# One 128x512 copy out of the attention sums moved from VectorE to ScalarE, and one split moved by a step, in a post-layernorm transformer block

## The chip, the cores and the metric

The kernel runs on one core of one Trainium2 chip. The metric is the device time of one launch in microseconds, over the whole program. Lower is better. The kernel before was run three times; its median is 903.82 us, from 902.37 to 905.44.

## The reference

One transformer block over 16 batches of 512 tokens with 128 features, all in float32:

```python
x = _layernorm(x + attn(x))      # 16 heads of 8 features, causal, softmax
x = _layernorm(x + ffn(x))       # weights of +1/-1 from booleans

# attn
qkv = x @ c_attn_w + c_attn_b
scores = q @ k.T / sqrt(8);  mask above the diagonal;  a = softmax(scores)
a[head 0, 1, 2] *= 1.6 on one third of the queries' tokens each, then renormalised
out = (a @ v) @ c_proj_w + c_proj_b

# ffn
h = s0 * (concat([x, -x]) @ pm1(k0));  h = relu(h) * 2      # 128 -> 512
h = s1 * (h @ pm1(k1));                h = relu(h) * 2      # 512 -> 512
h = s2 * (h @ pm1(k2))                                      # 512 -> 128
```

The kernel keeps float32 accuracy in the feed-forward part by splitting each activation into a part rounded to the matmul's type (`x1_hi`, `h_hi`) and the rest (`x1_lo`, `h_lo`), and multiplying both.

## The kernel before

**Loop.** Every engine has its own program, and all of them walk the same schedule: iteration n belongs to the attention of batch n, and has four groups g of four heads, each with ten steps t. A place in it is written (g, t). In iteration n other batches have their turn at fixed places: the projection, the first layernorm and the first feed-forward layer of batch n - 1, the second and third layer of batch n - 2, the query and key products of batch n + 2. The table `PLACES` (line 46) gives for each of these the step at which TensorE fills one of two PSUM banks `bank_ps`, and the step at which ScalarE or VectorE empties it. The order of each engine's instructions is exactly that of this table; nothing is reordered at run time. Iteration 16, which has no attention of its own, uses a second table.

**What stands in a step.** TensorE (function `iteration` of the tensor block) issues in each step first the scores of a coming batch from which row maxima are taken (`max_scores`, L959, into a ring of three PSUM buffers `max_ps`), then the scores of batch n (`scores`, L983, into two PSUM buffers `score_ps`), then at steps 1, 3 and 7 the sums of attention weights times values (`sums`, L1018, into the one PSUM buffer `av_ps`), then the bank of that step. ScalarE takes the exponential of each `score_ps` (L651). VectorE takes the row maxima (`take_max`, L779). GpSimd masks the exponentials and computes most of the low parts.

**The sums.** `av_ps` collects two groups of heads, g = 0 and 1 or g = 2 and 3, and is then copied to `avT[:, 0]` or `avT[:, 1]`. The first pair is complete after the sums at (2, 7) and is copied by VectorE at (2, 9), in `first_sums_out` (L823 to L827). The second is copied by ScalarE at (0, 8) of the next iteration, in `sums_out` (L654 to L656). TensorE's next sums into `av_ps`, at (3, 1), wait for the copy (`av_out`, L1002). `avT` is read again by TensorE at (1, 1).

**From the first layernorm to the feed-forward part.** TensorE transposes the normalised batch n - 1 at (2, 5) (`x1T`). ScalarE reads that bank twice at (2, 5): into `x1_hi` (L662) and into `full` (L643). VectorE subtracts the two into `x1_lo` (`low_part`, L865); its step is `SPLIT_STEPS["x1T"]`. At (2, 8) TensorE begins the first layer of the feed-forward part with `ffn0_0`; it waits for `x1_lo` ahead of its first matmul (L1044). `ffn0_1` follows at (2, 9), `ffn0_2` at (3, 0), `ffn0_3` at (3, 1), and each is read twice by ScalarE, at (2, 8), (2, 9), (3, 1) and (3, 3). The second layer begins with `ffn1_0` at (3, 5) on TensorE. It goes into the bank that `ffn0_3` has filled, so it waits until ScalarE has read that one.

Which row maxima VectorE takes in a step is set by `max_steps` (L311): one in most steps, none at (2, 1), (2, 2) and (2, 7). At (2, 6) it takes the maxima of two blocks, of 384 and of 128 columns.

Of the kernel before, what the change touches and what calls it, by code (L numbers as in the profile page):

```python
# [32 lines left out]
ACT = mybir.ActivationFunctionType  # L33
# [54 lines left out]
FFN2_STEPS = ((0, 6), (0, 6), (0, 6), (0, 6))  # L88
FFN2_STEPS_OF_END = ((1, 3), (1, 3), (1, 3), (1, 5))

SPLIT_STEPS = {"x1T": (2, 5), "ffn0_0": (2, 9), "ffn0_1": (3, 0), "ffn0_2": (3, 2), "ffn0_3": (3, 3),
              "ffn1_0": (3, 7), "ffn1_1": (3, 9), "ffn1_2": (0, 3), "ffn1_3": (0, 4)}
LAST_SPLIT_OF_END = (1, 3)

# [15 lines left out]
COPIES_IN_FRONT = 6  # L110

SUM_STEPS = ((1, 3, 7, 7), (1, 3, 7, 7), (1, 3, 7, 7), (1, 3, 7, 7))
SUMS_OUT = (0, 8)
SUMS_OUT_BY_DVE = (2, 9)


class At:
# [19 lines left out]
def block_kernel(nc, x, w_qkv, b_qkv, w_proj, b_proj, k0, k1, k2, s0, s1, s2, out):  # L137
# [7 lines left out]
    G = 4  # L145
# [10 lines left out]
    def live(b):  # L156
        return 0 <= b.c < B
# [19 lines left out]
    def use_of(b, what):  # L177

        return use(b + -BATCH_OF[what], what)

    with ExitStack() as ctx:
        def sb(name, shape, dt=F32):
            return ctx.enter_context(nc.sbuf_tensor(name, shape, dt))
# [7 lines left out]
        av_ps = ctx.enter_context(nc.psum_tensor("av_ps", [P, S], F32))  # L191
# [34 lines left out]
        avT = sb("avT", [P, 2, S])  # L226
# [52 lines left out]
        summed = sem("summed")  # L279
        av_out = sem("av_out")  # L280
# [24 lines left out]
        def wait_full(eng, u):  # L305
            eng.wait_ge(bank_full[u[0]], u[1])
# [31 lines left out]
        def split_step_of(n, what):  # L338
            return LAST_SPLIT_OF_END if behind_attention(n) and what == "ffn1_3" else SPLIT_STEPS[what]

# [288 lines left out]
        @block.scalar  # L629
        def _(act):  # L630
            for i in range(2):
                for half in range(2):
                    start = D * i + 64 * half
                    with nc.allow_non_contiguous_dma(reason="64 words"):
                        nc.scalar.dma_start(bqk[64 * half:64 * half + 64, i:i + 1],
                                     b_qkv[start:start + 64].rearrange("(h r) -> r h", r=R)).then_inc(bqk_loaded, 16)
            act.wait_ge(consts_ready, 1)
            nc.scalar.activation(exp_one[:], ident[0:1, 0:1], ACT.Exp)
            act.wait_ge(bqk_loaded, 16 * 4)

            def take(u, out_ap, func, **kw):
                wait_full(act, u)
                nc.scalar.activation(out_ap, bank_ps[:, u[0], :], func, **kw).then_inc(bank_free[u[0]], 1)  # L643

            def exp(n, g, t):
                act.wait_ge(scored, n.times(G * STEPS, STEPS * g + t + 1))
                if n.c == 0 and g == 0 and t == 0:
                    act.wait_ge(setup_step, 9)
                if t == 0 and not (n.c * G + g < 2):
                    act.wait_ge(summed, n.times(G, g - 1))  # L650
                nc.scalar.activation(e[g % 2][:, t, :], score_ps[:, t % 2, :], ACT.Exp,  # L651
                                     scale=SCALE).then_inc(exped, 1)

            def sums_out(b):  # L654
                act.wait_ge(summed, b.times(G, 4))
                nc.scalar.activation(avT[:, 1, :], av_ps[:], ACT.Copy).then_inc(av_out, 1)  # L656

            def activation_out(b, k, what, func, **kw):
                hi = x1_hi[:] if what == "x1T" else h_hi[int(what[3])][:, int(what[5]), :]
                u = use_of(b, what)  # L660
                wait_full(act, u)
                nc.scalar.activation(hi, bank_ps[:, u[0], :], func, **kw)  # L662
                if b.c * 9 + k >= 2:
                    act.wait_ge(split_ready, b.times(9, k - 1))
                take(use_of(b, what), full[:, full_slot(b, k), :], func, **kw)

            def rowmax_rows(b, half):

                wait_free(act, use_of(b, f"rowmax{half}"))
                nc.scalar.dma_start(stack[b.parity][MAX_ROW:ALL_ROWS, HALF * half:HALF * half + HALF, 0, :],  # L670
                                    rowmaxT[:]).then_inc(rowmax_in[half], 16)

            def iteration(n):
                for g in range(G):
                    for t in range(STEPS):
                        if live(n):
                            exp(n, g, t)
                        if (g, t) == NEGMAX_ROWS[0] and live(n + 1):
                            rowmax_rows(n + 1, 0)
                        if (g, t) == NEGMAX_ROWS[1] and live(n):  # L680
                            rowmax_rows(n, 1)
                        if (g, t) == SUMS_OUT and live(n + -1):
                            sums_out(n + -1)
                        for what, d, _, step in places(n):
                            b = n + d
                            if step != (g, t) or not live(b):
                                continue
                            if what[:4] == "ffn1":
                                activation_out(b, 5 + int(what[5]), what, ACT.Relu, scale=scales2[:, 1:2])
                            if what == "xT":  # L690
                                if live(b + -2):
                                    wait_full(act, use_of(b + -2, "v"))
                                take(use_of(b, what), xT[b.parity][:], ACT.Copy)
                            if what in ("q", "k"):
                                i = "qk".index(what)
                                if i == 0 and b.c > 0:
                                    act.wait_ge(split_step, b.times(3))
                                if i == 0 and b.c > 1:
                                    for half in range(2):
                                        wait_stacked(act, b + -2, half)  # L700
                                u = use_of(b, what)
                                wait_full(act, u)
                                nc.scalar.activation(parts[b.parity][:, 3 * i, :], bank_ps[:, u[0], :], ACT.Identity,
                                                     bias=bqk[:, i:i + 1])
                                take(u, qk[:, i, :], ACT.Identity, bias=bqk[:, i:i + 1])
                            if what == "ffn2T":
                                take(use_of(b, what), attnT[:], ACT.Identity, scale=scales2[:, 2:3])
                            if what == "attnT":
                                take(use_of(b, what), attnT[:], ACT.Copy)
                            if what == "x1T":  # L710
                                activation_out(b, 0, what, ACT.Copy)
                            if what[:4] == "ffn0":
                                activation_out(b, 1 + int(what[5]), what, ACT.Relu, scale=scales[:, 0:1])
                        if (g, t) == MIDDLE_STEP and n.c == FIRST:
                            act.wait_ge(first_rest, 1)
                            nc.scalar.activation(parts[0][:, 1, :], qk[:, 0, :], ACT.Copy).then_inc(first_middle, 1)
                            act.wait_ge(split_step, 1)
                            nc.scalar.activation(parts[0][:, 4, :], qk[:, 1, :], ACT.Copy).then_inc(split_step, 1)
                        elif (g, t) == MIDDLE_STEP and live(n + 2):
                            act.wait_ge(split_step, (n + 2).times(3, 1))  # L720
                            nc.scalar.activation(parts[n.parity][:, 1:5:3, :], qk[:], ACT.Copy).then_inc(split_step, 1)  # L721

            run(iteration)


        @block.vector
        def _(dve):
# [92 lines left out]
                                        mult[:, :, 1:2].unsqueeze(3).broadcast_to([P, T, 1, R]),  # L820
                                        ALU.mult).then_inc(v_ready, 1)

            def first_sums_out(b):  # L823
                dve.wait_ge(summed, b.times(G, 2))
                if b.c > 0:
                    wait_full(dve, use_of(b + -1, "tok_1"))
                nc.vector.tensor_copy(avT[:, 0, :], av_ps[:]).then_inc(av_out, 1)  # L827

            def normalise(b, k):

                u = use_of(b, f"tok_{k}")
# [36 lines left out]
            def iteration(n):  # L868
                for g in range(G):
                    for t in range(STEPS):  # L870
                        for b, quarter, step in max_steps(n, g, t):
                            take_max(b, quarter, step)
                        for what, d, _, step in places(n):
                            b = n + d
# [23 lines left out]
                        for what in SPLIT_STEPS:  # L898
                            b = n + BATCH_OF[what]
# [5 lines left out]
                            elif split_by_dve(b, what):  # L905
# [2 lines left out]
                                if not last_batch(b):  # L908
                                    dve.wait_ge(split_ready, b.times(9, 8))
                                low_part(b, 1 + FT * layer + m, h_hi[layer][:, m, :], h_lo[layer][:, m, :])  # L910
                        if (g, t) == SUMS_OUT_BY_DVE and live(n):
                            first_sums_out(n)
                        ln_stats, ln_var = LN_STATS, LN_VAR
                        if behind_attention(n):
                            ln_stats, ln_var = LN_STATS_OF_END, LN_VAR_OF_END
# [242 lines left out]
```

## Time and profile before

| | |
|---|---|
| median of three runs | 903.82 us |
| the profiled execution's own time | 902.37 us |
| its span, first to last instruction | 899.9 us |
| busy in the span: PE, DVE, ACT, POOL | 92%, 69%, 66%, 58% |
| mean granted clock of TensorE | 0.983 |

PE is TensorE's matmuls, PEld its weight loads, DVE is VectorE, ACT ScalarE, POOL GpSimd. A time in a row is the start in microseconds from the first instruction. Where one instruction starts on an engine before the one ahead of it has ended, the two overlap in the engine's pipeline; the distance between two starts (the pitch) is then what one instruction costs the engine. An instruction whose row has no bracket began without idle time before it; a bracket gives the idle time and what ended it. In the steady part one iteration takes some 50.1 us. The rows come from iteration 6 where nothing else is said.

### The profile page before, as it was taken

To read this page: it belongs to the slowest core of one execution; us is meant where nothing else is said; L and a number is where in the kernel's file an instruction comes from. 1 tells how busy PE (TensorE), PEld (TensorE's weight loads), DVE (VectorE), ACT (ScalarE), POOL (GpSimd) and SP (SyncE) were. 2 spreads that over 40 slices of the span, in tenths; PEclk is the share of its full clock that TensorE was granted. 3 is DMA by queue.
4 is the path that set the end of the run, shared out by engine and by line. 5 is a ranking of instruction groups with operands and counts; after the bars stand their busy time and mean duration, and the time that the engine had idled before them with its cause. 6 is when DMAs were issued, how large, how long until landed. Compare 5 with 4: busy or idle time off the path is not lost.

```text
span 899.9 us, 17053 instructions
## 1 busy us (share of the span) xinstructions
PE 824.0 (92%) x5696; PEld 435.1 (48%) x5696; DVE 625.2 (69%) x2633; ACT 597.0 (66%) x1075; POOL 523.7 (58%) x763
## 2 busy tenths in 40 slices
PE   4498499999999999999999999999999999999875
PEld 1134244545455554546455554545455554545444
DVE  3387477695958678695958687685958687784234
ACT  3126267786776777786776767676776777586843
POOL 4205146574766758575756658575756658375732
PEclk9999899999999999999999999999999999999987
DMA  5735554535353544535353545545353535300000
GB/s 106 89 42 62 68 69 55 77 44 85 47 83 46 73 59 55 89 50 81 45 83 48 76 53 78 67 47 82 48 83 47 80 37 76 56 15 12 24 1 24
DMA packets 65742, 53.17 MB, mean 59 GB/s; under 512 B 5015, under 2 KB 63351, under 8 KB 65655
## 3 DMA queue, kind: packets, MB, share of 16 engines
q1 hardware_dynamic: 63542, 49.72, 40.3%
q0 software_dynamic: 960, 1.58, 1.4%
q10 hardware_dynamic: 1152, 0.79, 0.6%
q8 instruction: 45, 0.74, 0.4%
q14 instruction: 43, 0.34, 0.2%
HBM read 9.24 MB, written 4.19 MB: 15 GB/s over the span
## 4 chain that ended last, share of the span: by engine, by line
PE 44%; DVE 21%; ACT 12%; DMA 8%; POOL 8%; issue 7%; SPq 1%; ACTq 0%; POOLq 0%; DVEq 0%
DVE max_ps L779 10%; PE bank_ps L1045 7%; PE av_ps L1018 7%; PE max_ps L959 7%; PE bank_ps L1046 6%; PE score_ps L983 6%; DMA stack<-rowmaxT 5%; ACT e L651 5%; ACT full L643 3%; ACT h_hi L662 3%; PE bank_ps L1093 3%; POOL res L552 3%; DMA stack<-parts 3%; PE bank_ps L942 2%; PE bank_ps L1082 2%
## 5 line engine op out<-in xcount | busy, mean ns | idle before, releaser
L779 DVE CUSTOM_DVE_ANT_0 max_ps<-max_ps,future 128x512 f32<-128x512 f32 (+3 forms) x1024 | 473.5, 520 | 211.2 <-PE max_ps L959 209.3
L651 ACT ACTIVATE e<-score_ps 128x512 f32<-128x512 f32 x640 | 367.0, 611 | 256.2 <-PE score_ps L983 254.6
L959 PE MATMUL max_ps<-stack 72*128 72x512 bf16 (+3 forms) x1024 | 247.9, 312 | 20.7 <-DMA stack<-parts 12.9
L983 PE MATMUL score_ps<-stack 75*128 75x512 bf16 (+3 forms) x1024 | 243.6, 302 | 17.4 <-DMA stack<-rowmaxT 13.4
L512 POOL TENSOR_SCALAR_AFFINE_SELECT e<-e 128x512 f32<-128x512 f32 x256 | 159.4, 634 | 155.4 <-ACT e L651 155.4
L520 POOL TENSOR_TENSOR h_lo<-full,h_hi 128x512 fp32r<-128x512 f32 x119 | 150.5, 1273 | 82.4 <-ACT full L643 82.3
L1018 PE MATMUL av_ps<-e,vaug 128*25 128x512 f32 (+3 forms) x2048 | 176.5, 440 | 0.0
L959 PEld LDWEIGHTS max_ps<-stack 72*128 72x128 bf16 x1024 | 82.4, 99 | 149.3 <-issue 67.0
L779 DVE DVE_READ_ACCUMULATOR2_ANT rowmax<- 128x1 f32 x1024 | 144.3, 141 | 0.0
L983 PEld LDWEIGHTS score_ps<-stack 75*128 75x128 bf16 x1024 | 91.4, 98 | 89.5 <-ACT e L651 28.7
L1045 PE MATMUL bank_ps<-h_hi,w 128*128 128x512 f32 x256 | 110.3, 431 | 3.6 <-ACT full L643 2.9
L1046 PE MATMUL bank_ps<-h_lo,w 128*128 128x512 f32 x256 | 102.9, 402 | 0.0
L662 ACT ACTIVATE h_hi<-bank_ps,scales 128x512 fp32r<-128x512 f32 x128 | 89.7, 701 | 12.1 <-PE bank_ps L1046 11.3
L643 ACT ACTIVATE full<-bank_ps,scales 128x512 f32<-128x512 f32 x128 | 90.5, 707 | 0.0
L1018 PEld LDWEIGHTS av_ps<-e,vaug 128*25 128x25 f32 x2048 | 42.2, 102 | 55.4 <-issue 50.3
L1045 PEld LDWEIGHTS bank_ps<-h_hi,w 128*128 128x128 f32 x256 | 49.3, 193 | 32.8 <-ACT full L643 15.2
L552 POOL TENSOR_SCALAR res<-res,rstd,shift 128x128 f32<-128x128 f32 x120 | 59.3, 507 | 1.6
L540 POOL TENSOR_TENSOR rstd<-var_eps,minus_half 128x4 f32<-128x4 f32 x32 | 32.5, 1016 | 41.1 <-DVE var_eps L854 41.1
L1046 PEld LDWEIGHTS bank_ps<-h_lo,w 128*128 128x128 f32 x256 | 49.4, 193 | 8.7
L495 POOL TENSOR_TENSOR qk<-qk,parts 128x1024 f32<-128x1024 f32 x15 | 32.0, 2131 | 36.2 <-ACT qk L643 36.2
L1093 PE MATMUL bank_ps<-xT,wqk 128*128 128x512 f32 x64 | 39.7, 712 | 1.5 <-ACT xT L643 1.5
L497 POOL TENSOR_TENSOR parts<-qk,parts 128x1024 bf16<-128x1024 f32 x15 | 32.0, 2133 | 12.5 <-ACT parts L721 12.5
(96 smaller groups left out, 727.2 us busy)
## 6 DMA issues: line engine op xcount, KB each, us to landing
stack<-parts SPq DMA_DIRECT2D x276, 128.0 KB
x_in<-in_L_attn_hidden_states SPq DMA_DIRECT2D x16, 256.0 KB, 15.0
x_res<-in_L_attn_hidden_states SPq DMA_DIRECT2D x16, 256.0 KB, 2.8
out_x<-res SPq DMA_DIRECT2D x16, 256.0 KB, 3.2
stack<-parts POOLq DMA_DIRECT2D x12, 128.0 KB, 12.9
stack<-rowmaxT ACTq DMA_DIRECT2D x32, 24.0 KB
e<-in_L_ffn_k SPq DMA_DIRECT2D x1, 256.0 KB, 3.2
e<-in_L_attn_c_attn_w SPq DMA_DIRECT2D x1, 128.0 KB, 2.8
```

The lines of the kernel that those rows point to most:

```text
L512: last = nc.gpsimd.affine_select(out=ap, in_=ap, compare_op=ALU.is_ge, fill=0.0, base=0, pattern=[[0, 4], [1, P]], channel_multiplier=-1)
L520: nc.gpsimd.tensor_tensor(h_lo[layer][:, m, :], whole, hi.bitcast(F32), ALU.subtract).then_inc(split_ready, 1)
L552: ins = nc.gpsimd.tensor_scalar(x[:, t, :], x[:, t, :], rstd[:, i, t:t + 1], shift[:, i, t:t + 1], ALU.mult, ALU.add)
L643: nc.scalar.activation(out_ap, bank_ps[:, u[0], :], func, **kw).then_inc(bank_free[u[0]], 1)
L651: nc.scalar.activation(e[g % 2][:, t, :], score_ps[:, t % 2, :], ACT.Exp, scale=SCALE).then_inc(exped, 1)
L662: nc.scalar.activation(hi, bank_ps[:, u[0], :], func, **kw)
L779: return nc.vector.tensor_tensor_reduce(out=scored_block, in0=scored_block, in1=future[:, P * (T - 1 - qt):S], scale=1.0, scalar=NEG, op0= ...
L959: return nc.tensor.matmul(out_ap[:, col:col + width], st[0:QK_ROWS, h, 0, P * qt:P * qt + P], st[0:QK_ROWS, h, 1, 0:width], start=True, st ...
L983: return nc.tensor.matmul(out_ap[:, col:col + width], st[0:ALL_ROWS, h, 1, P * kt:P * kt + P], st[0:ALL_ROWS, h, 0, P * kt:S], start=True, ...
L1018: last = nc.tensor.matmul(av_ps[32 * j:32 * j + ODD, P * kt:S], vals, src, start=(order == 0 and not odd), stop=(order == 3 and odd == 1))
L1045: nc.tensor.matmul(bank, w, hi, start=(i == 0), stop=False)
L1046: last = nc.tensor.matmul(bank, w, lo, start=False, stop=(i == len(pairs) - 1))
```

## The change

The copy of the first pair of sums leaves VectorE; ScalarE makes it at the same step (2, 9), behind the exponential of that step and ahead of its two readings of `ffn0_1`. `sums_out` now serves both pairs. The step at which VectorE makes `x1_lo` goes from (2, 5) to (2, 6), which on VectorE is behind the row maxima of step (2, 6) instead of ahead of them.

```diff
-SPLIT_STEPS = {"x1T": (2, 5), "ffn0_0": (2, 9), ...
+SPLIT_STEPS = {"x1T": (2, 6), "ffn0_0": (2, 9), ...
-SUMS_OUT = (0, 8)
-SUMS_OUT_BY_DVE = (2, 9)
+SUMS_OUT = ((0, 8), (2, 9))
...
-            def sums_out(b):
-                act.wait_ge(summed, b.times(G, 4))
-                nc.scalar.activation(avT[:, 1, :], av_ps[:], ACT.Copy).then_inc(av_out, 1)
+            def sums_out(b, pair):
+                act.wait_ge(summed, b.times(G, 2 * pair + 2))
+                if pair == 0 and b.c > 0:
+                    wait_full(act, use_of(b + -1, "tok_1"))
+                nc.scalar.activation(avT[:, pair, :], av_ps[:], ACT.Copy).then_inc(av_out, 1)
...
-                        if (g, t) == SUMS_OUT and live(n + -1):
-                            sums_out(n + -1)
+                        if (g, t) in SUMS_OUT:
+                            if g == 0 and live(n + -1):
+                                sums_out(n + -1, 1)
+                            if g == 2 and live(n):
+                                sums_out(n, 0)
...
-            def first_sums_out(b):
-                dve.wait_ge(summed, b.times(G, 2))
-                if b.c > 0:
-                    wait_full(dve, use_of(b + -1, "tok_1"))
-                nc.vector.tensor_copy(avT[:, 0, :], av_ps[:]).then_inc(av_out, 1)
...
-                        if (g, t) == SUMS_OUT_BY_DVE and live(n):
-                            first_sums_out(n)
```

## Rows read from the trace of the kernel before

**Rows 1.** The page: busy time by engine, and the last chain by engine.

```profile
PE 824.0 (92%) x5696; PEld 435.1 (48%) x5696; DVE 625.2 (69%) x2633; ACT 597.0 (66%) x1075; POOL 523.7 (58%) x763
...
PE 44%; DVE 21%; ACT 12%; DMA 8%; POOL 8%; issue 7%; SPq 1%; ACTq 0%; POOLq 0%; DVEq 0%
```

**Rows 2.** Busy time by stretch: length; then PE, PEld, DVE, ACT, POOL; clock; DMA.

```profile
388.80:396.70 7.90, 7.68 (x65) 3.32 (x65) 7.76 (x41) 6.39 (x13) 6.80 (x13) 1.00 0.47 64
396.70:404.00 7.30, 7.09 (x47) 2.81 (x45) 5.60 (x22) 7.30 (x14) 7.07 (x13) 1.00 0.58 70
404.00:427.00 23.00, 23.00 (x152) 14.03 (x153) 12.76 (x55) 15.33 (x28) 12.29 (x13) 1.00 0.56 81
```

**Rows 3.** The chain of work from 395 to 405 us: start, length, what.

```profile
395.72 0.29 PE score_ps L983 x2
...
403.91 0.50 PE bank_ps L1045
```

**Rows 4.** Timeline of ACT: start, length, line, operation, tiles, count.

```profile
396.69 0.69 ACT L662 ACTIVATE h_hi<-bank_ps,scales 128x512 fp32r<-128x512 f32 x1
...
397.85 0.60 ACT L651 ACTIVATE e<-score_ps 128x512 f32<-128x512 f32 x1
398.32 0.70 ACT L662 ACTIVATE h_hi<-bank_ps,scales 128x512 fp32r<-128x512 f32 x1
398.89 0.71 ACT L643 ACTIVATE full<-bank_ps,scales 128x512 f32<-128x512 f32 x1
...
403.07 0.78 ACT L643 ACTIVATE full<-bank_ps,scales 128x512 f32<-128x512 f32 x1
```

**Rows 5.** Timeline of DVE over the same steps.

```profile
395.11 0.69 DVE L865 TENSOR_TENSOR x_lo<-full,x_hi 128x512 fp32r<-128x512 f32 x1
395.72 0.56 DVE L779 CUSTOM_DVE_ANT_0 max_ps<-max_ps,future 128x384 f32<-128x384 f32 x1
...
396.44 0.47 DVE L779 CUSTOM_DVE_ANT_0 max_ps<-max_ps,future 128x256 f32<-128x256 f32 x1
...
397.97 0.68 DVE L827 COPY avT<-av_ps 128x512 f32<-128x512 f32 x1
...
401.12 0.70 DVE L779 CUSTOM_DVE_ANT_0 max_ps<-max_ps,future 128x512 f32<-128x512 f32 x1 [1.15 <-PE max_ps L959]
```

**Rows 6.** Timeline of PE over the same steps.

```profile
395.95 0.47 PE L1045 MATMUL bank_ps<-x_hi,w 128*128 128x512 f32 x1
...
399.12 1.06 PE L1018 MATMUL av_ps<-e,vaug 128*25 128x512 f32 x8
...
403.32 0.38 PE L983 MATMUL score_ps<-stack 75*128 75x384 bf16 x2
```

**Rows 7.** The copies: L827 over the run (min/median/max ns); ACT's timeline around others.

```profile
L827 DVE COPY avT<-av_ps x16: 683/685/687, 90.6 to 841.8; 128x512 f32<-128x512 f32 x16
...
92.24 1.08 ACT L651 ACTIVATE e<-score_ps 128x512 f32<-128x512 f32 x2 [1.87 <-PE score_ps L983]
...
377.60 0.59 ACT L656 ACTIVATE avT<-av_ps 128x512 f32<-128x512 f32 x1
378.07 1.09 ACT L651 ACTIVATE e<-score_ps 128x512 f32<-128x512 f32 x2
```

**Rows 8.** `x1_lo` and the first `ffn0_0` matmul in iterations 1, 2 and 15.

```profile
142.60 0.69 DVE L865 TENSOR_TENSOR x_lo<-full,x_hi 128x512 fp32r<-128x512 f32 x1 [0.89 <-ACT full L643]
...
192.76 0.69 DVE L865 TENSOR_TENSOR x_lo<-full,x_hi 128x512 fp32r<-128x512 f32 x1
193.60 0.47 PE L1045 MATMUL bank_ps<-x_hi,w 128*128 128x512 f32 x1
...
841.16 0.69 DVE L865 TENSOR_TENSOR x_lo<-full,x_hi 128x512 fp32r<-128x512 f32 x1 [4.09 <-ACT full L643]
841.99 0.47 PE L1045 MATMUL bank_ps<-x_hi,w 128*128 128x512 f32 x1
```

**Rows 9.** Waits over the run: who for whom, us in total, times, longest.

```profile
PE score_ps L983 <- DMA stack<-rowmaxT: 13.4, 5, 10.8
```

More of the change, by code:

```diff
@@ L89 @@
 FFN2_STEPS_OF_END = ((1, 3), (1, 3), (1, 3), (1, 5))
-SPLIT_STEPS = {"x1T": (2, 5), "ffn0_0": (2, 9), "ffn0_1": (3, 0), "ffn0_2": (3, 2), "ffn0_3": (3, 3),
+SPLIT_STEPS = {"x1T": (2, 6), "ffn0_0": (2, 9), "ffn0_1": (3, 0), "ffn0_2": (3, 2), "ffn0_3": (3, 3),
               "ffn1_0": (3, 7), "ffn1_1": (3, 9), "ffn1_2": (0, 3), "ffn1_3": (0, 4)}
```

## The prediction, made before the changed kernel was run

> **What bounds the kernel now.** I read the page first. PE is busy for 92% of the span, DVE for 69%, ACT for 66%; the chain that ended last is PE for 44%, DVE for 21%, ACT for 12% [rows 1]. By these averages the change looks sensible or neutral: it takes 16 copies from the second busiest engine and gives them to the third. But the averages mix stages, so I read the chain in order of time over one steady iteration, and then the busy time by stretch. An iteration takes 50.1 us (VectorE's copy starts at 90.6 in the first and at 841.8 in the sixteenth [rows 7]), and the chain repeats with it. From about 404 to 427 us of iteration 6 it is PE, which is busy for all of 23.00 us. Then it goes over DVE's row maxima and the layernorm. Just ahead of 404 lies a short stretch in which ACT is busy for 7.30 of 7.30 us, DVE for only 5.60 [rows 2]. There the chain is ACT: exponentials and the double readings of `ffn0_0` to `ffn0_3`, back to back, until the second reading of `ffn0_3`, from 403.07 to 403.85 [rows 4], releases PE's `ffn1_0` at 403.91 [rows 3]. Step (2, 9), where the copy is to be made, lies at the beginning of this stretch. Its entry is a chain of its own: VectorE's `x1_lo` starts at 395.11 [rows 5], `ffn0_0` on PE at 395.95 [rows 6], and ACT's first reading at 396.69 [rows 4]. The change touches both: the entry, and the stretch.
>
> **The copy on ACT.** The trace has the same copy from the same PSUM buffer on ACT, L656. It starts at 377.60 and the next exponential starts at 378.07: it costs ACT 0.47 us, though its row lasts 0.59 [rows 7]. The neighbours bound this. In the stretch itself the exponential at 397.85 is followed after 0.47 by `h_hi`, and `h_hi` at 398.32 after 0.57 by `full` [rows 4]; 0.59, the whole row, is the upper end. The lower end is 0, if something else were as late as ACT, and I looked for it: PE's last score ahead of `ffn1_0` runs from 403.32 for 0.38 [rows 6], so PE is free by 403.70 and then waits for ACT until 403.91. ACT is the later of the two already now, and each delay of it shows in full. I take 0.47. The new waits of the instruction cost nothing: VectorE's copy has the same ones at the same step, and its row shows no idle time ahead of it [rows 5]. What queues behind the copy on ACT is `h_hi` of `ffn0_1` and everything to 404; PE waits for that.
>
> The copy has to be done for PE's sums at (3, 1), now at 399.12 [rows 6]. The exponential ahead of it starts at 397.85 and takes 0.47, so on ACT the copy would run from 398.32 to 398.91, ahead of 399.12; DVE's ends at 398.65 [rows 5]. No new wait there, with 0.2 us to spare.
>
> Iterations 1 to 15 have the saturated stretch. Iteration 0 has no feed-forward work, and ACT idles for 1.87 us behind its step (2, 9) [rows 7]: nothing there. Cost: 15 x 0.47 = 7.1 us. Bounds: 0 and 15 x 0.59 = 8.9.
>
> The Trainium skill ("ScalarE: Activation LUTs", What ACT_TABLE_LOAD costs) prices an ACTIVATE with immediate operands at 186 ns plus 0.833 ns a column, with 93 ns of overlap between neighbours: as an estimate 0.52 us for 512 columns, and 15 x 0.52 = 7.8 us. The trace's pitch of 0.47 is a little below it, and the duration decides.
>
> **The copy off DVE.** It takes 0.685 us in each of its 16 rows [rows 7]. Soon behind it DVE idles: 1.15 us ahead of the maximum at 401.12, waiting for PE [rows 5]. So the freed 0.685 us becomes more idle time: gain 0. The upper bound of the gain is 15 x 0.685 = 10.3 us, if all of it shortened the chain.
>
> **The split one step later.** `x1_lo` starts at 395.11. In the new order the maxima of (2, 6) come first. They now occupy 395.72 to 396.44, that is 0.72 us, without idle time ahead of them [rows 5], so their scores were ready. So `x1_lo` starts 0.72 us later. Is there slack on PE? The first `ffn0_0` matmul starts 0.84 us after the start of `x1_lo` in iterations 2 and 6, and 0.83 in iteration 15, where `x1_lo` came 4.09 us late and PE certainly waited for it [rows 5, 6, 8]. The same distance where the wait is certain and where it is not shown means that `x1_lo` is the releaser in all. The slack is near nothing, and nearly the whole 0.72 reaches `ffn0_0`, and ACT's `h_hi` at 396.69 with it; ACT enters the saturated stretch that much later. Bounds: 0 (PE's own queue, whose score at 395.72 the chain names there [rows 3], would have to be late by as much) and 0.72. I take 0.72.
>
> How often? `x1_lo` is made in iterations 1 to 16. In iteration 1 DVE sat idle for 0.89 us ahead of it [rows 8], which is room for the 0.72 of maxima. Iterations 15 and 16 have no maxima at (2, 6), as no further batch follows. That leaves 2 to 14: 13 x 0.72 = 9.4 us. DVE's own later work does not move: with the maxima and `x1_lo` exchanged, the next maximum still starts at 396.44. Nor is anything won by the earlier maxima; PE's next scores did not wait for them.
>
> **The sum.** Both delays lie one behind the other on one chain, entry and stretch, so they add: 7.1 + 9.4 = 16.5 us. From 404 on PE has no idle time in which to win it back (23.00 of 23.00) [rows 2]. A small part may return: PE's scores waited five times for the transfer of the row maxima, 13.4 us in all, of which 10.8 are one wait at the start [rows 9]. The other 2.6 us are jitter of that transfer behind others that were issued before the delay; with everything 1.2 us later it has more time to land. Between 0 and 2.6; I take 1.0. Result 15.5 us. On the profiled execution's own 902.37 us (span 899.9 and 2.5 around it) that is 917.9. That execution was the fastest of three, 1.45 below the median; on the median it is 903.8 + 15.5 = 919.3 us.
>
> **The rivals.**
> - *Only one of the two counts.* If PE's own queue is as late as `x1_lo`, the copy's 7.1 us stay: 910.9. If ACT's stretch has room after all, because its reading of `ffn0_3` need not be so early, the 9.4 stay: 913.2. For it: the chain names PE, not DVE, ahead of 395.95 [rows 3]. Against: the constant 0.84, and ACT busy 7.30 of 7.30. Chance 0.16 together.
> - *DVE is the bound and is relieved.* In the stretch before, DVE is busy 7.76 of 7.90 us [rows 2], and it holds 21% of the chain. If its backlog were what sets the row maxima and by them the next scores, the freed 0.685 us would shorten each iteration: 903.8 - 10.3 = 893.5 us, faster. It decides from the point where DVE no longer idles behind step (2, 9). Against it stands the 1.15 us of idle time at 401.12. Chance 0.08. The Trainium skill ("Perfetto Trace Analysis", Optimizing Scalar/DVE Operations) advises moving work to Scalar where DVE is saturated, which would give this rival's time; the trace has DVE saturated in the stretch ahead of the copy and not in the one that holds it.
> - *Nothing shows.* Both moves lie under other work, or the two orders come out alike: 903.8. Against it, all of the above. Chance 0.06.
> - *Dearer.* The later copy also holds PE's sums at (3, 1), whose spare 0.2 us is small, and GpSimd, busy 7.07 of 7.30 us in the stretch [rows 2], becomes late with the low parts that `ffn1_0` needs. Another 0.3 us in 15 iterations: 919.3 + 4.5 = 923.8. Chance 0.05.
>
> **How the numbers follow.** My forecast has 0.65. Faster by over 0.3% (about what a measurement of this kernel can tell from no change) is 0.08, within 0.3% is 0.06, slower is 0.65 + 0.16 + 0.05 = 0.86. The forecast's own bounds are its 16.5 less 2.6 and up to 8.9 + 9.4 = 18.3, so 917.7 to 922.1; with the scatter of the runs and the case of only one counting the range goes from 909.5 to 923.5.
>
> **What would show it.** In the profile after, `ffn0_0` on PE again 0.84 us behind `x1_lo`, but the latter 0.7 us further from the end of ACT's reading; ACT's copy of `av_ps` 32 times, each second one between an exponential and `h_hi` with a pitch of 0.47; `h_hi` of `ffn0_0` to `ffn1_0` on PE 7.7 us instead of 7.2; the iteration 51.3 us long; DVE's idle time at (3, 0) to (3, 3) longer. An iteration of 50.1 us or less would show the prediction wrong; one of 50.6 to 50.9 that one of the two was covered.

## The result, and the profile after

The changed kernel takes 918.87 us (median of four runs, 918.21 to 923.49), against 903.85 for the one before. The ratio is 1.0173, with a 95% interval from 1.0146 to 1.0200: it is slower, by 15 us. The ratio rests on twenty executions of the changed kernel, from 913.90 to 923.49 with a median of 919.6. Ratios and intervals in this document are formed from fast runs alone, those within 1.5% of the fastest of their kernel, while medians and ranges are of all runs.

The page after, in the parts that answer to [rows 1] and its table: span, busy time, and the last chain by engine.

```profile
span 914.5 us, 17053 instructions
...
PE 828.8 (91%) x5696; PEld 434.6 (48%) x5696; DVE 621.7 (68%) x2617; ACT 606.6 (66%) x1091; POOL 525.7 (57%) x763
...
PE 43%; DVE 31%; ACT 10%; issue 6%; DMA 4%; POOL 4%; SPq 1%; ACTq 0%; POOLq 0%; DVEq 0%
```

The averages hardly move: ACT gains 9.6 us of busy time and stays at 66%, and every other engine's share is within one point. The span grew by 14.6 us. What moved is DVE's share of the chain, from 21% to 31%. The two halves of the change, timed alone further on, have 21% (the copy) and 31% (the split), so this shift is the split's.

The busy time by stretch in iteration 6, in the columns of [rows 2]. As there, the second stretch begins at ACT's first reading of `ffn0_0` (401.73), and the third 0.09 us behind the start of the second layer (409.45).

```profile
393.84:401.74 7.90, 7.07 (x63) 3.15 (x63) 7.72 (x37) 5.64 (x12) 7.63 (x15) 1.00 0.54 69
401.74:409.54 7.80, 7.13 (x47) 2.75 (x45) 5.18 (x18) 7.80 (x15) 6.34 (x11) 1.00 0.58 60
409.54:432.54 23.00, 23.00 (x152) 14.02 (x153) 12.29 (x54) 15.37 (x28) 12.30 (x13) 1.00 0.57 81
```

ACT is again busy throughout the second stretch, 7.80 of 7.80 us, now with 15 instructions where it had 14. DVE's idle time in it has grown from 1.70 to 2.62 us: the work taken off it has become idle time. In the first stretch PE has idle time (7.07 of 7.90 where it had 7.68 of 7.90), while DVE still has little. In the third PE has none in which to catch up.

The timeline of ACT, DVE and PE at the entry and over the stretch, in the form of [rows 4] to [rows 6]. First two rows of before: ACT's second reading of `x1T`, and what stands directly ahead of `x1_lo` on DVE.

```profile
394.49 0.59 ACT L643 ACTIVATE full<-bank_ps 128x512 f32<-128x512 f32 x1
...
395.08 0.14 DVE L779 DVE_READ_ACCUMULATOR2_ANT rowmax<- 128x1 f32 x1
```

The same two, and the rest, after.

```profile
398.72 0.59 ACT L642 ACTIVATE full<-bank_ps 128x512 f32<-128x512 f32 x1
...
399.30 0.59 DVE L783 CUSTOM_DVE_ANT_0 max_ps<-max_ps,future 128x384 f32<-128x384 f32 x1
...
400.06 0.14 DVE L783 DVE_READ_ACCUMULATOR2_ANT rowmax<- 128x1 f32 x1
400.06 0.78 DVE L863 TENSOR_TENSOR x_lo<-full,x_hi 128x512 fp32r<-128x512 f32 x1
400.77 0.42 DVE L783 CUSTOM_DVE_ANT_0 max_ps<-max_ps,future 128x256 f32<-128x256 f32 x1
...
406.19 0.70 DVE L783 CUSTOM_DVE_ANT_0 max_ps<-max_ps,future 128x512 f32<-128x512 f32 x1 [1.37 <-PE max_ps L955]
...
400.99 0.47 PE L1041 MATMUL bank_ps<-x_hi,w 128*128 128x512 f32 x1 [0.74 <-DVE x_lo L863]
...
404.17 1.06 PE L1014 MATMUL av_ps<-e,vaug 128*25 128x512 f32 x8
...
409.45 0.50 PE L1041 MATMUL bank_ps<-h_hi,w 128*128 128x512 f32 x1 [0.67 <-ACT full L642]
...
401.73 0.69 ACT L663 ACTIVATE h_hi<-bank_ps,scales 128x512 fp32r<-128x512 f32 x1 [0.85 <-PE bank_ps L1042]
402.32 0.68 ACT L642 ACTIVATE full<-bank_ps,scales 128x512 f32<-128x512 f32 x1
402.89 0.60 ACT L650 ACTIVATE e<-score_ps 128x512 f32<-128x512 f32 x1
403.37 0.61 ACT L657 ACTIVATE avT<-av_ps 128x512 f32<-128x512 f32 x1
403.84 0.71 ACT L663 ACTIVATE h_hi<-bank_ps,scales 128x512 fp32r<-128x512 f32 x1
```

Read it in the order of the chain. Before, `x1_lo` started (395.11) 0.03 us behind the end of ACT's reading (394.49 + 0.59 = 395.08). After, that reading ends at 399.31, but the maxima of (2, 6) come first on DVE, from 399.30, and `x1_lo` follows at 400.06: 0.72 us later than before, measured from the reading. From the end of the reading to the first matmul of `ffn0_0` it is 1.68 us (400.99) where it was 0.87 (395.95), so the entry lost 0.81 us. PE now shows a wait of 0.74 us for it where it showed none, and ACT a wait of 0.85 us for PE. Then the copy sits in ACT's queue: exponential at 402.89, copy at 403.37, `h_hi` at 403.84, so its pitch is 0.47 us. At the end of the stretch PE waits for ACT for 0.67 us. From ACT's first `h_hi` to `ffn1_0` it is 7.72 us (401.73 to 409.45), against 7.22 before.

The starts of `x1_lo` give the length of the iterations. Two of them in the kernel after (iterations 1 and 13), with the line of the waits over the run for `x1_lo`, and the one of before that answers to the second.

```profile
142.74 0.69 DVE L863 TENSOR_TENSOR x_lo<-full,x_hi 128x512 fp32r<-128x512 f32 x1
...
760.44 0.78 DVE L863 TENSOR_TENSOR x_lo<-full,x_hi 128x512 fp32r<-128x512 f32 x1
...
PE bank_ps L1041 <- DVE x_lo L863: 11.0, 14, 1.3
```

```profile
747.50 0.69 DVE L865 TENSOR_TENSOR x_lo<-full,x_hi 128x512 fp32r<-128x512 f32 x1
```

From iteration 1 to 13 it is 617.70 us after and, with [rows 8], 604.90 before: 12.80 us of the 14.6; the rest falls nearly all between there and iteration 15. The iterations after are 51.48 us each (51.41 the first). Those before are 50.15 in most cases, but 51.05, 51.00 and 51.17 in three and 50.40 in one. So the regular loss per iteration is 1.33 us, 16.0 us in twelve, and 3.1 us of irregular waits that the trace before holds have gone. The last row of the first fence is the sum of PE's waits for `x1_lo`: 11.0 us in 14 places, which before was 1.3 us in one (iteration 16).

### The profile page after: what moved, and what is told of

It is laid out like the page before. It is cut to its first block, busy times and chain, and to the rows that moved or that the text cites. A ratio compares the mean times of both kernels' runs of the same rounds, so it can differ in the third digit from the quotient of the medians.

```text
span 914.5 us, 17053 instructions
## 1 busy us (share of the span) xinstructions
PE 828.8 (91%) x5696; PEld 434.6 (48%) x5696; DVE 621.7 (68%) x2617; ACT 606.6 (66%) x1091; POOL 525.7 (57%) x763
## 4 chain that ended last, share of the span: by engine, by line
PE 43%; DVE 31%; ACT 10%; issue 6%; DMA 4%; POOL 4%; SPq 1%; ACTq 0%; POOLq 0%; DVEq 0%
DVE max_ps L783 16%; PE bank_ps L1041 8%; PE bank_ps L1042 7%; PE max_ps L955 7%; PE av_ps L1014 6%; PE score_ps L979 5%; ACT full L642 4%; ACT e L650 4%; PE bank_ps L1089 3%; DVE rowmax L783 3%; DVE stats L842 3%; DMA stack<-parts 2%; POOL h_lo L519 2%; ACT h_hi L663 2%; PE bank_ps L1078 2%
## 5 line engine op out<-in xcount | busy, mean ns | idle before, releaser
L955 PE MATMUL max_ps<-stack 72*128 72x512 bf16 (+3 forms) x1024 | 250.7, 315 | 20.6 <-DMA stack<-parts 12.7
L979 PE MATMUL score_ps<-stack 75*128 75x512 bf16 (+3 forms) x1024 | 246.2, 305 | 8.8 <-DMA stack<-rowmaxT 4.9
L1014 PE MATMUL av_ps<-e,vaug 128*25 128x512 f32 (+3 forms) x2048 | 179.0, 446 | 0.1
L1041 PE MATMUL bank_ps<-x_hi,w 128*128 128x512 f32 x64 | 31.4, 490 | 12.4 <-DVE x_lo L863 11.0
```

What stands on the lines that cost most here:

```text
L955: return nc.tensor.matmul(out_ap[:, col:col + width], st[0:QK_ROWS, h, 0, P * qt:P * qt + P], st[0:QK_ROWS, h, 1, 0:width], start=True, st ...
L979: return nc.tensor.matmul(out_ap[:, col:col + width], st[0:ALL_ROWS, h, 1, P * kt:P * kt + P], st[0:ALL_ROWS, h, 0, P * kt:S], start=True, ...
L1014: last = nc.tensor.matmul(av_ps[32 * j:32 * j + ODD, P * kt:S], vals, src, start=(order == 0 and not odd), stop=(order == 3 and odd == 1))
L1041: nc.tensor.matmul(bank, w, hi, start=(i == 0), stop=False)
```

## The experiments

They were run in three groups, each on a chip of its own, with the kernel before timed beside it: its medians there are 904.33 us (copy only to the fourth), 903.54 (before again to `ffn0_1` on VectorE) and 903.77 (the last three). A ratio is against the kernel before of the same group. The two repeats were run once each, with a profile. "Iteration" is the common length of iterations 2 to 12 from the starts of `x1_lo`. The start of the program varies from run to run: `x1_lo` of iteration 1 started at 140.9 us in one profile and at 148.9 in another. So the iteration tells more than the time.

| kernel | time, us | ratio (95%) | iteration, us |
|---|---|---|---|
| before | 903.85 | 1 | 50.15, three of 51.0 to 51.2 |
| after | 918.87 | 1.0173 (1.0146 to 1.0200) | 51.48 |
| copy only | 911.02 | 1.0081 (1.0059 to 1.0103) | 50.63, one of 50.74 and one of 51.00 |
| split only | 910.58 | 1.0072 (1.0054 to 1.0090) | 50.94 |
| after, copy at (2, 8) | 911.26 | 1.0081 (1.0059 to 1.0104) | 50.94 |
| copy at (2, 8), split at (2, 5) | 906.78 | 1.0028 (1.0011 to 1.0045) | 50.52, two of 50.7 |
| before again | 898.63 | one run | 50.17, one of 50.35 |
| copies of a quarter | 901.04 | 0.9967 (0.9946 to 0.9987) | 50.17 |
| six copies held | 906.71 | 1.0018 (0.9986 to 1.0049) | 50.17 |
| `ffn0_1` on VectorE | 898.70 | 0.9952 (0.9932 to 0.9972) | 49.87, waits of up to 0.8 in seven |
| the same, three held | 896.69 | 0.9927 (0.9905 to 0.9948) | 49.85 |
| the same, six held | 903.25 | 0.9993 (0.9969 to 1.0017) | 49.85, one of 50.05 |
| after again | 919.69 | one run | 51.47 |

**The two halves alone.**

```diff
 # copy only: on the kernel after
-SPLIT_STEPS = {"x1T": (2, 6), ...
+SPLIT_STEPS = {"x1T": (2, 5), ...
 # split only: on the kernel before
-SPLIT_STEPS = {"x1T": (2, 5), ...
+SPLIT_STEPS = {"x1T": (2, 6), ...
```

> The kernel after with x1_lo back at step (2, 5): only the copy has moved. My theory: the copy's pitch of 0.5 us lies on the ACT-bound stretch in each of 15 iterations whatever the entry does, so the steady iteration is 50.15 + 0.50 = 50.65 us, and the time 903.9 + 7.5 = 911.4 us, less up to 3 us if the waits of the scores for the row maxima's transfer, three of about 1 us in the trace before, are gone here as they are in the trace after: 908.4 to 911.4. Rival, only the split counts: 903.9, iteration 50.15. Rival, the copy also frees VectorE and this shortens the chain: under 903.9.

> The kernel before with x1_lo at step (2, 6): only the split has moved, the copy stays on VectorE. My theory: x1_lo ends 0.8 us later (0.72 us of maxima ahead of it and a row of 0.78 instead of 0.69), PE waits some 0.74 us for it in 13 iterations, the steady iteration is 50.15 + 0.81 = 50.96 us, the time 903.9 + 10.5 = 914.4, less up to 3 us of transfer waits: 911.4 to 914.4. With the first kernel of this call the two differences then add up to that of the whole change, about 15 us plus one more saving of the transfer waits. Rival, only the copy counts: 903.9. Rival, the x1_lo row is longer only because the copy has left VectorE: 0.69 here, iteration 50.87.

Measured: iterations of 50.63 and 50.94 us. The copy alone costs 0.48 us, the split alone 0.79; together 1.27 of the 1.33. Both rivals by which only one counts fall, and so does the one in which relieving VectorE helps. In time they are 911.0 and 910.6; the second is 0.8 us under the range I had given. The excesses over the 904.33 of their group are 6.7 and 6.25, which add up to 12.9 and not to 15. By the iterations the copy should cost 14 x 0.48 = 6.7, which it does, and the split 13 x 0.79 = 10.3, of which 4 us are missing (how often each counts: further on). The split-only profile has no long iteration, the copy-only one has two. So it may be that only the later split does away with the waits for the transfer. It is not shown: the start of the program alone varies by more than that. In the split-only kernel the timeline shows where its 0.79 goes, with the copy still on VectorE.

```profile
398.32 0.76 DVE L865 TENSOR_TENSOR x_lo<-full,x_hi 128x512 fp32r<-128x512 f32 x1
...
399.23 0.47 PE L1045 MATMUL bank_ps<-x_hi,w 128*128 128x512 f32 x1 [0.74 <-DVE x_lo L865]
...
407.18 0.50 PE L1045 MATMUL bank_ps<-h_hi,w 128*128 128x512 f32 x1 [0.21 <-ACT full L643]
```

The row of `x1_lo` is 0.76 or 0.77 us long in iterations 2 to 14; in the copy-only kernel all 16 are 0.69. So the lengthening belongs to the later step, not to the copy's leaving. In both orders a maximum over 128 columns stands directly ahead of `x1_lo`. The difference that the rows show is the start: 0.69 where `x1_lo` begins some 0.03 us or more behind the reading of that maximum's accumulator, released by ACT, and 0.76 to 0.79 where it begins together with it. Why is not shown. PE starts 0.91 us behind the start of `x1_lo` instead of 0.84. The wait at the end of the stretch is 0.21 us, as before the change: all of this cost lies at the entry.

**The same copy at another place.** It stands one step earlier on ACT, ahead of the reading of `ffn0_0`.

```diff
-SUMS_OUT = ((0, 8), (2, 9))
+SUMS_OUT = ((0, 8), (2, 8))
```

> The kernel after with the copy on ACT one step earlier, at (2, 8) instead of (2, 9), so ahead of the first reading of ffn0_0 and not between two readings. In the trace after ACT sits idle there for 0.85 us, waiting for PE's ffn0_0. My theory (the place on the chain sets the price, not the engine's work): the copy fits into that idle time, costs nothing, and the steady iteration falls from 51.48 to 50.98 us, the time from 918.9 to about 911.4. Rival, the copy's price is ACT's extra work wherever it stands: 51.48 and 918.9.

> The kernel before with the copy on ACT at (2, 8) and x1_lo left at (2, 5). Here ACT has no shown idle time at that place: the last exponential starts at 396.04 in the trace before, could be followed at 396.51, and the reading of ffn0_0 starts at 396.69, so 0.18 us are free. My theory: the copy costs 0.47 - 0.18 = 0.29 us, the steady iteration is 50.44, the time 903.9 + 4.4 = 908.3, less up to 3 us of transfer waits. Rival, price 0.47 anyhow: 50.62 and 911. Rival, no price: 50.15.

The first came out within 0.04 us: 50.94, that of the split alone. So the copy is free there, and having it off VectorE gains nothing either. Its timeline on ACT shows the idle time of 0.85 us cut to 0.36 by it:

```profile
403.57 0.59 ACT L657 ACTIVATE avT<-av_ps 128x512 f32<-128x512 f32 x1
404.52 0.69 ACT L663 ACTIVATE h_hi<-bank_ps,scales 128x512 fp32r<-128x512 f32 x1 [0.36 <-PE bank_ps L1042]
```

With `x1_lo` in its old place there is little to hide in, and the copy costs 0.37 us (50.52), between my 0.29 and the full 0.48. Of it 0.33 lie ahead of `h_hi`, which starts 1.07 us behind the first matmul of `ffn0_0` instead of 0.74. Same engine, same instruction, three prices: 0, 0.37 and 0.48.

**The irregular waits.** A repeat of the kernel before, and a version in which the nine copies that lie ahead of the row maxima's transfer are short.

> The kernel before, unchanged, for a second profile. The trace before has three iterations of 51.0 to 51.2 us among those of 50.15, where the transfer of the row maxima takes 7.2 to 7.4 us from issue to arrival and PE's first scores wait for it; four other kernels with a delay in the stretch have hardly any. If this is systematic, the second profile shows again several iterations some 1 us long and a stall-free length of 50.15; if it was chance, it shows none.

```diff
-src = parts[b.parity][64 * half:64 * half + 64, c:3 + a + 1:3 + a - c, :]
+cols = slice(0, S // 4 if half == 0 and b.c > 2 else S)
+src = parts[b.parity][64 * half:64 * half + 64, c:3 + a + 1:3 + a - c, cols]
```

> The kernel before with the nine copies of the first half of the stack, which are issued some 15 us ahead of the transfer of the row maxima, cut to a quarter of their columns from batch 3 on; it leaves out the rest of the query and key parts of these heads, so the numbers that the later batches compute with are stale. Theory: the long transfers of the row maxima come from queueing behind these copies. Then the transfer takes about 3 us in place of 4.3 to 7.4, no iteration is longer than 50.15, and the time falls by about 3 us, to 901. Rival: the transfer's length has nothing to do with them; the long iterations stay, and the time is 904.

The repeat had none of the three: 50.16 to 50.20, one iteration of 50.35, and 898.63 us, which is under all 27 other runs of its group (from 899.94). So the waits are not a fixed part of the kernel but differ between executions. How often they occur two profiles can't tell. The version with short copies settled where they come from. SyncE issues the load of `x_res` as soon as the transfer of the row maxima, issued by ACT, has arrived. The two issues in iteration 10 of the kernel before, with PE's wait, and then in the version with short copies:

```profile
604.94 0.72 ACTq L670 DMA_DIRECT2D stack<-rowmaxT  x1
...
612.29 0.37 SPq L432 DMA_DIRECT2D x_res<-in_L_attn_hidden_states  x1
...
612.32 0.39 PE L983 MATMUL score_ps<-stack 75*128 75x512 bf16 x1 [0.83 <-DMA stack<-rowmaxT]
```

```profile
604.77 0.72 ACTq L671 DMA_DIRECT2D stack<-rowmaxT  x1
607.46 0.37 SPq L433 DMA_DIRECT2D x_res<-in_L_attn_hidden_states  x1
```

That is 7.35 against 2.69 us. In the version with short copies every transfer of iterations 1 to 14 takes 2.67 to 2.79; in the kernel before it takes 4.3 to 7.4 in iterations 1 to 13, and 2.70 in iteration 14, ahead of which no copies are issued. So what is queued ahead of it sets its length. The Trainium skill ("Trainium Kernel Development and Optimization", Key Constraints) says that transfers issued from the SP, ACT and POOL queues run on the same DMA engines and interleave; the two issues here come from SP and ACT, and 7.35 against 2.69 us agrees. In time the version won 0.33% (0.9967), some 3 us, by its interval 1.2 to 4.9. If the shorter copies save nothing else, which no run shows, that is what the waits cost in an ordinary execution.

**Held copies, nothing left out.**

```diff
-stack_half(b, 0)
+stack_half(b, 0, pieces=range(3) if b.c > 2 else range(9))
...
 sp.dma_start(x_res[:], x_tok[n.times(1)]).then_inc(xres_loaded, 16)
+if live(n + 2) and (n + 2).c > 2:
+    stack_half(n + 2, 0, pieces=range(3, 9))
```

> The kernel before with six of these nine copies issued only after the row maxima have arrived, from batch 3 on; nothing is left out. By the queueing theory the transfer of the row maxima is short (about 3 us), the long iterations go, and the time falls by about 3 us to 901, unless the copies now arrive too late for the row maxima's scores some 20 us further on, which would show as waits of the max_ps scores for the copies and a time above 904.

In the profile it did what was expected, transfers of 2.7 us and iterations of 50.17. But its twelve times run from 899.3 to 919.0 and the median, 906.71 where 901 was expected, is no better than before. The profiled execution was one of the shortest (901.2) and shows no wait that would explain the long ones. This stays open.

**The opposite of the change.** If ACT bounds the stretch, work taken off it there should pay.

```diff
 # ACT at (2, 9) reads ffn0_1 once, into h_hi, and signals hi_read
+if (g, t) == (3, 0) and live(n + -1):
+    b = n + -1
+    u = use_of(b, "ffn0_1")
+    dve.wait_ge(hi_read, b.times(1, 1))
+    dve.wait_ge(split_ready, b.times(9, 1))
+    nc.vector.tensor_scalar(full[:, full_slot(b, 2), :], bank_ps[:, u[0], :], scales[:, 0:1],
+                            0.0, ALU.mult, ALU.max).then_inc(bank_free[u[0]], 1)
...
 # its low part: VectorE, step now (3, 1), instead of GpSimd (the waits that keep the order are left out here)
-return last_batch(b) or (behind_attention(b + 2) and what == "ffn1_3")
+return last_batch(b) or what == "ffn0_1" or (behind_attention(b + 2) and what == "ffn1_3")
```

> The opposite of the change: on the kernel before, the second reading of ffn0_1 (relu into full) goes from ACT to VectorE at step (3, 0), and its low part from GpSimd to VectorE at (3, 1), into the 1.7 us in which VectorE idles there; the copy stays on VectorE. If ACT is what bounds the stretch, h_hi of ffn0_0 to ffn1_0 on PE falls from 7.22 us by 0.2 to 0.35, where PE's own queue becomes the limit; 15 iterations give 3 to 5 us, so 899 to 901. If VectorE becomes late with the row maxima or with the copy's release of PE's sums, the time is 904 or more.

It takes 898.70 us, ratio 0.9952 (0.9932 to 0.9972), below the kernel before. ACT, VectorE and PE in the stretch:

```profile
396.29 0.69 ACT L668 ACTIVATE h_hi<-bank_ps,scales 128x512 fp32r<-128x512 f32 x1
...
400.93 1.08 ACT L654 ACTIVATE e<-score_ps 128x512 f32<-128x512 f32 x2 [0.18 <-PE score_ps L996]
...
398.78 0.74 DVE L909 TENSOR_SCALAR full<-bank_ps,scales 128x512 f32<-128x512 f32 x1
...
402.68 0.57 DVE L785 CUSTOM_DVE_ANT_0 max_ps<-max_ps,future 128x384 f32<-128x384 f32 x1 [0.55 <-PE max_ps L972]
...
403.23 0.50 PE L1058 MATMUL bank_ps<-h_hi,w 128*128 128x512 f32 x1
```

The stretch is 6.94 us (396.29 to 403.23), 0.28 less than before, and ACT idles in it for the first time, waiting for PE: the bound has passed to PE's own queue. VectorE does 1.4 us more work there and still waits for PE at 402.68. The Trainium skill ("Perfetto Trace Analysis", Optimization Strategy) says that the most-contended engine can change over a kernel; the trace agrees, with VectorE 69% and ACT 66% busy over the span but ACT at 7.30 of 7.30 us in this stretch.

Seven of its iterations are up to 0.8 us longer, through the transfer of the row maxima. The last three runs put both together, and repeated the kernel after.

> Both gains together: the second reading and the low part of ffn0_1 on VectorE, and the last three of the nine copies issued only after the row maxima have arrived. With ffn0_1 on VectorE alone the stall-free iteration was 49.87 us, but eight iterations had waits for the row maxima's transfer of up to 0.8 us, 3.3 us in all. If holding three copies is enough to shorten the transfer, all iterations are 49.87 and the time falls from 898.7 by about 3 us to 895.5. Rival: the held copies delay something further on in some executions, as the wide scatter of the version with six held copies suggests (899.3 to 919.0): then the median is at or above 898.7.

> The same with six copies held, which on the kernel before made every transfer 2.7 us long. Profile: all iterations 49.87 us. Time 895.5 if the scatter of the earlier version with six held copies was chance; a median above 900 and a scatter of over 10 us if holding them is what causes it.

> The changed kernel, unchanged, for a second profile. Expected: stall-free iterations of 51.48 us again and none longer, since in each kernel with a delay ahead of it the transfer of the row maxima has had slack; the span differs from 914.5 only by what happens ahead of iteration 1.

With three copies held, 896.69 us, ratio 0.9927 (0.9905 to 0.9948), from 895.8 to 898.7 in six runs: the best median of this study, with all iterations at 49.85 and transfers of 2.66 to 2.75 us. The 895.5 that I had expected was 1.2 us too low. The intervals with and without the held copies overlap, so the times alone do not show what holding three adds; the iterations do. With six held the scatter came back, 893.2 to 922.6 in twelve runs, against 900.3 to 907.1 in 17 runs of the kernel before in this group. So the wide scatter appeared in both kernels with six held and not in the six runs with three. Why is open. The repeat of the kernel after has iterations of 51.46 to 51.48 and none longer.

## Why the prediction was right, and where its steps were not

The prediction was 919.3 us and the result is 918.9. Part of that closeness is luck, two errors of opposite sign. The regular cost was forecast as 16.5 us and is 17 to 17.5 (14 copies at 0.48 to 0.50 and 13 splits at 0.79 to 0.81). The return was forecast as 1.0 us; to come from there to the measured 15.0 it must be 2 to 2.5.

- **The stretch and the engine.** Right. ACT is full there; the copy's price lies behind it, at PE's wait for the last reading. The page's averages, by which the change looked neutral, say nothing of it: ACT is at 66% before and after.
- **The copy: 0.47 us.** Right: pitch 0.47, stretch longer by 0.50, the half alone 0.48. The price hangs on the place: it is 0 one step earlier in the same kernel.
- **VectorE relieved: gain 0.** Right. Its idle time in the stretch went from 1.70 to 2.62 us, and with the copy off VectorE and free on ACT the iteration is that of the split alone.
- **The dearer rival.** It did not come. The copy on ACT ends at 403.98 (403.37 + 0.61), PE's sums at (3, 1) start at 404.17 without idle time, so the 0.2 us to spare held.
- **The split: 0.72 us.** Right in mechanism, mis-sized: it is 0.79. The start of `x1_lo` moved by 0.72, as forecast. What failed is the constant 0.84 us from `x1_lo` to the first matmul, which the prediction expected to see again: it is 0.93 in the kernel after and 0.91 in the split-only one, as the row of `x1_lo` became 0.76 to 0.79 us long. Its conclusion held: PE's wait of 0.74 us shows that `x1_lo` is the releaser and that nearly the whole delay arrived. DVE's later work moved too, against the prediction: the next maximum started 1.36 us behind the end of ACT's reading (396.44) and starts 1.46 behind it after (400.77).
- **The sum per iteration.** 0.47 + 0.72 = 1.19 was forecast, 1.33 measured. In the kernel after the entry is longer by 0.81 and the stretch by 0.50, together 1.31. The halves alone give 0.79 + 0.48 = 1.27; so 0.06 us appears only when both are changed, for a reason that no run shows.
- **The count.** Iterations 2 to 14 for the split were right: in iterations 1, 15 and 16 `x1_lo` still starts 0.03 us behind ACT's reading and is 0.69 long. For the copy it is 14 and not 15. Iteration 15 has it too, and its stretch is longer by 0.50 us, but from its `x1_lo` to the end of the run it is 58.7 us before (841.16 to 899.9) and 58.5 after (856.02 to 914.5). Why it costs nothing there is open.
- **What returns: 1.0 us of at most 2.6.** This step missed, and it is the largest miss. Between the two profiles 3.1 us came back. I knew that the transfer would have more time, but called it jitter and took less than half of the 2.6. Two things can have given the slack; that they did is argued. The copies ahead of the transfer are issued before the delay and the transfer after it, so more of them have drained: in the split-only kernel the transfers average 4.9 us (iterations 2 to 13), in the two profiles of after 5.4 and 5.2, in the two of before 5.8 and 5.6. And the copy on ACT delays PE but hardly the transfer: it was issued 0.34 us behind `ffn1_0` before (404.25 and 403.91), and 0.13 ahead of it after (409.32 and 409.45). Against the second stands the copy-only kernel, whose transfers average 6.0 us and which has two long iterations.
- **The base.** The 3.1 us vary between executions, as the repeat without them shows; the version with short copies suggests that an ordinary one has about as much. The prediction should have taken the regular 50.15 as its base and the waits as a term of their own.

## What to carry to other kernels

Before work is moved to an engine with a lower average, look at that engine in the stretch where the work will stand: its pitch there is the price if it is full, and a step earlier or later it can be free. For a step that is only put behind another, look at the distance from its start to its consumer wherever it occurs; if it is the same where a wait is certain, there is no slack, and the delay arrives whole. The distance itself can grow a little in the new order, here from 0.84 to 0.93 us. And where a transfer's arrival varies, treat what is queued ahead of it as a term of the sum.

## What the runs showed that was not expected

- The same subtraction of 128x512 values on VectorE, in both cases directly behind a maximum over 128 columns, has a row of 0.69 us where it begins 0.03 us behind the reading of the maximum's accumulator, and of 0.76 to 0.79 where it begins together with it.
- A transfer of 24 KB took 2.7 us with six or fewer copies of 128 KB issued ahead of it, and from iteration 1 on up to 7.35 us behind nine, whose first was issued some 15 us earlier.
- TensorE's clock does not explain the result. Its granted clock is 1.00 in all three stretches, before and after, which is the level of 2.4 GHz. In the kernel after the mean over the run was 0.958 in one profile and 0.986 in the other, with iterations of 51.48 and 51.47 us.
